# Zeros by transfers, row norms by logarithm and exponential, and an earlier last third of the transposes in a fused transformer kernel

## The edit

The zeros of Qd and Vm are copied by five transfers from a strip of S2 that GpSimd sets to zero at the start; they are issued among the loads of the input. GpSimd's other fills of that kind also move to the start, and the clamp of the table moves to VectorE behind its front steps. A row norm is exp(-0.5 * ln(var + eps)) on ScalarE, in all blocks. The softplus of the gammas and the table load move ahead of the front's steps. The small tiles of the attention's projection are prepared by GpSimd and ScalarE, and only the projection waits for them. In TensorE's step of the attention the last third of the transposes stands ahead of the next scores. Signals of a stage share semaphores with those of the stage before.

```diff
-        def fill_tiles(pool):
+        def zero_tiles(pool):
             g = nc.gpsimd
-            g.memset(Vm[:], 0.0).then_inc(w_gpsimd, 1)
-            g.memset(Qd[:], 0.0).then_inc(w_gpsimd, 1)
+            g.memset(S2[:, P * HALF:], 0.0).then_inc(w_gpsimd, 1)
             g.memset(S2[:, 0:P * HALF], -NEG)
-            g.memset(S2[:, P * HALF:], 0.0)
-            g.memset(causal[:], 0.0)
-            pool.wait_ge(w_gpsimd, 1)
+            g.memset(causal[:], 0.0).then_inc(w_gpsimd, 1)
+
+        def zero_transfer(sp, n):
+            width = 2 * P * HALF
+            flat = Qd[:].rearrange("p u j h q -> p (u j h q)") if n < 2 else Vm[:].rearrange("p u c -> p (u c)")
+            at = width * (n % 2)
+            sp.wait_ge(w_gpsimd, 1)
+            sp.dma_start(flat[:, at:at + width], S2[:, P * HALF:]).then_inc(zeroed, 16)
+            if n == 3:
+                sp.dma_start(flat[:, 2 * width:], S2[:, P * HALF:P * HALF + 2 * (VM_COLS + P) - 2 * width]).then_inc(zeroed, 16)
+
+        def one_columns(pool):
+            g = nc.gpsimd
+            pool.wait_ge(zeroed, 80)
...
             def norm_moments(dve, norm, b, u, rows):
-                st = Steps(dve, norm["moment_steps"], 2, b)
+                st = Steps(dve, norm["moment_steps"], 1, b)
...
-                st.link(last)
-                nc.vector.tensor_scalar(norm["var"][:, u], norm["moments"][:, u, :, 1], norm["eps"], None,
-                                        ALU.add).then_inc(norm["has_var"].sem, 1)
+                last.then_inc(norm["has_var"].sem, 1)
 
             def norm_roots(act, norm, b, u):
                 act.wait_ge(norm["has_var"].sem, norm["has_var"].done(b))
-                nc.scalar.activation(norm["std"][:, u], norm["var"][:, u], ACT.Sqrt).then_inc(norm["has_std"].sem, 1)
+                nc.scalar.activation(norm["log"][:, u], norm["moments"][:, u, :, 1], ACT.Ln,
+                                     bias=norm["eps"]).then_inc(norm["has_rstd"].sem, 1)
+                act.wait_ge(norm["has_rstd"].sem, norm["has_rstd"].event(b, 0, 0))
+                nc.scalar.activation(norm["rstd"][:, u], norm["log"][:, u], ACT.Exp, scale=-0.5).then_inc(norm["has_rstd"].sem, 1)
 
             def norm_apply(dve, norm, b, u, rows, into, signal):
-                st = Steps(dve, norm["apply_steps"], 1 + norm["masked"], b)
-                dve.wait_ge(norm["has_std"].sem, norm["has_std"].done(b))
-                st.link(nc.vector.reciprocal(norm["rstd"][:, u], norm["std"][:, u]))
+                st = Steps(dve, norm["apply_steps"], 1, b)
+                dve.wait_ge(norm["has_rstd"].sem, norm["has_rstd"].done(b))
...
-                    with sp.Fori(0, B // 2) as i:
-                        for u in range(2):
-                            after(sp, "tok", 2 * i + u, 2)
-                            sp.dma_start(chunks[:, u, :], x_chunks[:, bass.ds(2 * i + u, 1), :]
-                                         .rearrange("p b c -> p (b c)")).then_inc(x_landed[u], 16)
+                    for b in range(B):
+                        after(sp, "tok", b, 2)
+                        sp.dma_start(chunks[:, b % 2, :], x_chunks[:, b, :]).then_inc(x_landed[b % 2], 16)
+                        if b % 2 and 0 < b // 2 <= 4:
+                            zero_transfer(sp, b // 2 - 1)
...
+                    a.preload_act_table_set("natural_log_exp_and_others")
+                    soft_logarithms(act)
                     pipeline(act, step, AHEAD, BEHIND)
-                    soft_logarithms(act)
...
+                    zero_tiles(pool)
...
                     pipeline(pool, step, AHEAD, BEHIND)
-                    fill_tiles(pool)
-                    pool.wait_ge(tables_landed, 16)
-                    g.tensor_scalar(tables[:, 0], tables[:, 0], 1e-10, None, ALU.max)
+                    one_columns(pool)
...
                     fold_weights(dve)
                     pipeline(dve, step, AHEAD, BEHIND)
+                    dve.wait_ge(tables_landed, 16)
+                    v.tensor_scalar(tables[:, 0], tables[:, 0], 1e-10, None, ALU.max)
+                    dve.wait_ge(w_gpsimd, 2)
+                    v.tensor_scalar(causal[:, 2 * P - QB:], w("last_key"), -1.0, None, ALU.mult)
                     soft_gammas(dve)
...
                     def projection(b, u):
+                        pe.wait_ge(prepared, 3)
                         pe.wait_ge(o_ready.sem, o_ready.done(b))
...
                             projection(b - 2, u)
+                        if there(-1):
+                            transposes(b - 1, 1 - u, (2,))
                         if there(2):
                             scores(b + 2, u, range(0, 2))
-                        if there(-1):
-                            transposes(b - 1, 1 - u, (2,))
-                    pe.wait_ge(prepared, 3)
                     pipeline(pe, step, AHEAD, BEHIND)
...
-                    act.wait_ge(prepared, 3)
-                    a.preload_act_table_set("natural_log_exp_and_others")
+                    act.wait_ge(prepared, 2)
+                    a.activation(out_wb[0:D], w("out_w"), ACT.Copy)
+                    a.activation(out_wb[D:D + 1], w("out_b")[D:D + 1], ACT.Copy).then_inc(prepared, 1)
                     pipeline(act, step, AHEAD, BEHIND)
+
+                @block.gpsimd
+                def _(pool):
+                    g = nc.gpsimd
+                    g.memset(out_wb[:], 0.0)
+                    g.memset(oT[:], 0.0)
+                    g.memset(Ex[:, :, PACKED:], 0.0).then_inc(prepared, 1)
+                    pool.wait_ge(prepared, 1)
+                    g.memset(oT[D:D + 1], 1.0).then_inc(prepared, 1)
```

More of the change, by code:

```diff
@@ L26 @@
 STEPS_TO_FILL = 2
-STEPS_TO_ABS = 17
-STEPS_TO_FOLDED = 15
+STEPS_TO_ABS = 8
+STEPS_TO_FOLDED = 18
 NEG = -1e30
@@ L174, in layer_stats @@
                 nch, per = 4, B * TT // 4
-                steps_before = sum(2 if m else 2 * nch + 2 for m in layernorms[:-1])
+                steps_before = sum(1 if m else 2 * nch + 1 for m in layernorms[:-1])
                 if on_the_way:
@@ L202, in _ @@
                         v.tensor_scalar(var[:], moments[:, :, 1], eps, None, ALU.add).then_inc(has_var, 1)
-                        dve.wait_ge(has_std, turn + 1)
-                        st.link(v.reciprocal(rstd[:], std[:]))
+                        dve.wait_ge(has_std, 2 * turn + 2)
                         st.link(v.tensor_tensor(
-                            rstd[:].rearrange("p (b t) -> p b t", t=TT), rstd[:].rearrange("p (b t) -> p b t", t=TT),
+                            rstd[:].rearrange("p (b t) -> p b t", t=TT), std[:].rearrange("p (b t) -> p b t", t=TT),
                             bcast(w("pad_mask")[:, None, :], [P, B, TT]), ALU.mult))
@@ L212, in _ @@
                         act.wait_ge(has_var, turn + 1)
-                        nc.scalar.activation(std[:], var[:], ACT.Sqrt).then_inc(has_std, 1)
+                        nc.scalar.activation(std[:], var[:], ACT.Ln).then_inc(has_std, 1)
+                        act.wait_ge(has_std, 2 * turn + 1)
+                        nc.scalar.activation(std[:], std[:], ACT.Exp, scale=-0.5).then_inc(has_std, 1)
         fill_w, fill_x = sb(top, "fill_w", [P, P], BF16), sb(top, "fill_x", [P, 512], BF16)
@@ L228, in build @@
         soft = sb(top, "soft", [P, 4])
+        small_eps = sb(top, "small_eps", [P, 2])
         keep_low, keep_high = sb(top, "keep_low", [P, D]), sb(top, "keep_high", [P, D])
@@ L243, in build @@
         Z_BANK, QK_BANK, V_BANK = 3, 4, 5
-        def fill_tiles(pool):
+        zeroed = sem("tiles_zeroed")
+        def zero_tiles(pool):
             g = nc.gpsimd
-            g.memset(Vm[:], 0.0).then_inc(w_gpsimd, 1)
-            g.memset(Qd[:], 0.0).then_inc(w_gpsimd, 1)
+            g.memset(S2[:, P * HALF:], 0.0).then_inc(w_gpsimd, 1)
             g.memset(S2[:, 0:P * HALF], -NEG)
-            g.memset(S2[:, P * HALF:], 0.0)
-            g.memset(causal[:], 0.0)
-            pool.wait_ge(w_gpsimd, 1)
+            g.memset(causal[:], 0.0).then_inc(w_gpsimd, 1)
[10 more added lines that the diff above has]
+            pool.wait_ge(zeroed, 80)
             for u in range(2):
@@ L264, in fold_weights @@
             assert st.n == STEPS_TO_FILL
+            v.memset(small_eps[:, 0:1], 1e-5)
+            v.memset(small_eps[:, 1:2], 1e-12)
             dve.wait_ge(loaded, 16)
             st.link(v.tensor_tensor(keep_high[:], w("sqrt_beta"), w("sqrt_beta"), ALU.mult))
+            st.step(v.tensor_scalar(soft[:, 0:1], w("gammas"), -1.0, None, ALU.mult))
+            st.step(v.tensor_scalar(soft[:, 2:3], w("gammas"), 0.0, None, ALU.max))
             st.link(v.tensor_scalar(keep_low[:], keep_high[:], -1.0, 1.0, ALU.mult, ALU.add))
             st.link(v.tensor_scalar(keep_high[:], keep_high[:], 1.0, None, ALU.add))
+            at_abs = st.step(v.tensor_tensor(soft[:, 1:2], soft[:, 0:1], w("gammas"), ALU.min))
+            assert at_abs == STEPS_TO_ABS
```

(51 more changed lines are left out.)

## What the kernel has to compute

```python
# tokens
mu = jnp.mean(y, axis=-1, keepdims=True)
var = jnp.mean(jnp.square(y - mu), axis=-1, keepdims=True)
return (y - mu) * jax.lax.rsqrt(var + EPS) * gamma + beta
...
# first attention: its input is a row norm of h
low = low.transpose(0, 2, 1) + conv_b
high = x - low
hid = _layernorm(low + sqrt_beta ** 2 * high + x, ln_w, ln_b)
q, k, v = (proj(q_w, q_b), proj(k_w, k_b), proj(v_w, v_b))
scores = jnp.einsum('bhqd,bhkd->bhqk', q, k) / jnp.sqrt(jnp.float32(dk))
p_ = jax.nn.softmax(jnp.where(mask, scores, -1e+32), axis=-1) * mask
distcum = jnp.cumsum(p_, axis=-1)
disttotal = p_.sum(-1, keepdims=True)
dist = jax.lax.stop_gradient(jnp.sqrt(jnp.clip((disttotal - distcum) * pos, 0.0)))
gamma = -jax.nn.softplus(gammas)[None]
total_effect = jnp.clip(jnp.exp(dist * gamma), 1e-05, 100000.0)
scores = jnp.where(mask, scores * total_effect, -1e+32)
p = jax.nn.softmax(scores, axis=-1)
out = jnp.einsum('bhqk,bhkd->bhqd', p, v)
```

## The kernel as it stood

| | before |
|---|---|
| median of 3 runs | 1107.15 us (1101.98 to 1111.5) |
| profiled execution, its own time | 1097.57 us |
| its span in the profile | 1095.7 us |
| busy: TensorE, VectorE, ScalarE, GpSimd | 814.7, 837.9, 576.9, 123.4 us |
| granted TensorE clock, mean | 0.842 of full speed |
| front block, about | 0 to 145 us |
| attention block, about | 145 to 540 us |
| front step (97.86 to 104.58 us on VectorE) | 6.7 us |
| attention step (303.68 to 326.47 us on VectorE) | 22.8 us |
| ScalarE and VectorE busy in 200 to 500 us | 272.4 and 256.4 of 300 us |
| TensorE busy in 200 to 500 us | 224.0 of 300 us |

### One profiled run, no edit

The page is one execution under the profiler, slowest core; times in us unless marked ns, Lnnn a source line. Parts: engine busy times, 40 slices in busy tenths (PEclk is TensorE's granted clock), DMA queues, the critical chain, the costliest instruction groups (busy, mean ns, idle before and its releaser), DMA issues. The chain is left out here.

```text
span 1095.7 us, 19327 instructions
## 1 busy us (share of the span) xinstructions
PE 814.7 (74%) x5708; PEld 662.6 (60%) x5734; DVE 837.9 (76%) x2874; ACT 576.9 (53%) x1244; POOL 123.4 (11%) x94
## 2 busy tenths in 40 slices
PE   7787454677767777667447988898676868589987
PEld 5676334566766666656425777777455656366765
DVE  5778857998888888884347888888378888577775
ACT  1333147998999899995302333333133333256653
POOL 1111500000000000000001111121044444000000
PEclk8979585888888888886758999999798889689888
DMA  2004000000000000000000000000000000000000
GB/s 59 20 19 156 5 5 6 6 8 5 5 7 7 5 5 6 6 3 3 0 1 1 1 0 0 0 0 1 1 1 0 0 0 2 0 2 0 0 0 39
DMA packets 53612, 10.57 MB, mean 10 GB/s; under 512 B 51009, under 2 KB 53057, under 8 KB 53185
## 3 DMA queue, kind: packets, MB, share of 16 engines
q1 hardware_dynamic: 53568, 10.04, 4.6%
HBM read 6.89 MB, written 1.05 MB: 7 GB/s over the span
## 5 line engine op out<-in xcount | busy, mean ns | idle before, releaser
L686 PE MATMUL psum<-QK,Qd 128*128 (+12 forms) x512 | 108.1, 371 | 32.8 <-DVE top L840 27.2
L686 PEld LDWEIGHTS psum<-QK,Qd 128*128 128x128 f32 x512 | 98.5, 242 | 44.6 <-DVE top L840 28.4
L698 PE MATMUL psum<-W,S 128*128 128x128 f32 x384 | 65.4, 326 | 62.0 <-ACT S L786 54.9
L714 PE MATMUL psum<-PT,Vm 128*128 128x128 f32 (+1 forms) x512 | 94.9, 341 | 18.5 <-ACT PT L795 13.8
L1166 POOL TENSOR_TENSOR Wn<-Wn,winv 128x1024 f32<-128x1024 f32 x16 | 32.0, 2000 | 606.1 <-DVE winv L1204 606.1
L698 PEld LDWEIGHTS psum<-W,S 128*128 128x128 f32 x384 | 55.9, 174 | 68.1 <-ACT S L786 58.8
L714 PEld LDWEIGHTS psum<-PT,Vm 128*128 128x128 f32 x512 | 78.0, 198 | 28.2 <-issue 14.3
L849 DVE TENSOR_TENSOR_SCAN Ex<-tables_sb,Ex 128x2176 f32<-128x2176 f32 x16 | 75.1, 4692 | 24.3 <-ACT Ex L755 24.2
L765 ACT ACTIVATE Ex<-Ex,scale 128x256 f32<-128x256 f32 (+15 forms) x256 | 78.1, 397 | 11.3 <-DVE Ex L859 11.3
L840 DVE CUSTOM_DVE_ANT_0 S<-psum,causal 128x256 f32<-128x256 f32 (+15 forms) x256 | 61.3, 296 | 29.1 <-PE psum L686 21.8
L219 PE MATMUL psum<-fill_x,fill_w 128*128 128x512 bf16 x190 | 73.0, 455 | 12.1 <-SPq L336 9.7
(11 more groups left out here) (303 smaller groups left out, 1920.1 us busy)
## 6 DMA issues: line engine op xcount, KB each, us to landing
tables_sb<-tables SPq DMA_DIRECT2D x1, 2176.0 KB, 8.2
chunks<-x_chunks SPq DMA_DIRECT2D x16, 128.5 KB, 2.1
Qd<-QK SPq DMA_DIRECT2D x128, 8.0 KB
W<-weights SPq DMA_DIRECT2D x1, 1842.0 KB, 12.3
Vm<-V SPq DMA_DIRECT2D x32, 32.0 KB, 2.3
out<-h_all SPq DMA_DIRECT2D x1, 1024.0 KB, 3.8
W<-weights SPq DMA_DIRECT2D x1, 655.5 KB, 4.1
```

Source lines behind the costliest of these rows:

```text
L686: last = t_.matmul(psum[:, (u * NB + n) % 2, at:at + SPAN[j]], Qd[:, u, j].rearrange("p h q -> p (h q)"), QK[:, bass.ds(b * ROWS, SPAN[j]) ...
L698: last = t_.transpose(psum[:, 2 + 2 * ((3 * u + c) % 2) + n // 4, (n % 4) * P:(n % 4 + 1) * P], S2[:, at:at + P], ident)
L714: last = t_.matmul(psum[:, 6 + u, kb * P:ROWS], vm[kb], mine, start=(h == 0 and kb == 0), stop=(h == H - 1 and kb == 0), skip_group_check= ...
```

## On the chip

Faster: a run takes 4.2% less time than it did.

The changed kernel takes 1059.74 us (median of 4 runs, 1058.64 to 1061.08), against 1105.37 us for the kernel before (median of 4 runs, 1101.98 to 1111.5). The ratio is 0.9582, with a 95% interval of 0.9535 to 0.9629. In a second comparison, made together with one of the experiments, it was 1062.1 against 1106.88 us, 0.9609 (0.9569 to 0.9648). The ratios are formed from the fast executions alone, so they are not quite the quotients of the medians. The profiled execution took 1058.64 us, 38.9 us less than that of before (1097.57 us).

What follows compares the result with a forecast made beforehand. VectorE was taken to bound the front step, TensorE soon instead, with ScalarE busiest in the attention. Gains of 14.5 - 2 + 9 + 5 + 8 + 2 = 36.5 us gave 1070 us, range 1050 to 1088.

Steps and rivals of the forecast that it cites:

- The row norms: Front: two instructions leave each of three norms, about 1 us a step; 0.6 us counted, 9 us over 15 steps.
- The step that failed: Front: TensorE, about 6 us busy per step with its filling products, will soon bound instead, so 0.6 us counts.
- the forecast's 6.7 us: Front: the length of the steady step, which VectorE was said to bound.
- VectorE freed of GpSimd's fills and clamp: End of the front: VectorE's reciprocal and mask product last 9.56 and 5.39 us beside GpSimd's work; about 14.5 us go.
- Handover: Before first scores: VectorE's 2.54 us and the scores' 5.40 us waits shrink, about 5 us; the clamp costs VectorE about 2.
- The last third ahead of the scores: Attention: ScalarE stands 24.4 us in 320 us for these transposes; 0.6 of 1.8 us a step kept, 8 over 14 steps.
- The objection that the forecast raised: Attention: next scores, then weighted values and remaining scores, start later, so VectorE gets masks late; only 0.6 of 1.8 us kept.
- The forecast's way to slower: Attention: delayed scores put TensorE on VectorE's loop, steps 3 us longer, 45 us lost against 28 gained; slower by over 1%: 0.02.
- The other row norms: Row norms other than the front's: they give 2 us.

## Afterwards

### Why the prediction was right in the total and wrong in two of its terms

The forecast was 1070 us (range 1050 to 1088), a gain of 36.5 us; 1059.74 us was measured, a gain of 45.6 us between medians and 39 us between the two traced executions. The main cause is that VectorE set the pace of the front, and the change took instructions off it there and took GpSimd's fills and clamp out of its way. The first scores start at 108.8 instead of 148.0 us: with the old row norms alone put back they start at 128.6 us and the kernel takes 1081.24 us, with the fills alone put back at 120.5 us and 1070.37 us.

**The row norms, forecast 9 us, measured about 20.** The step that failed was that TensorE, "about 6 us busy per step", would soon bound the front instead, so that of about 1 us saved per step only 0.6 would count. Both numbers were off. The 6 us of TensorE came from stretches in which its clock was low for part of the time: at full clock (granted clock 1.00) it had 4.7 us of work in a step of 7.02 us, at half clock 6.8 us in a step of 7.22 us. So TensorE had room as long as its clock was up. And the six instructions that left each step (the addition of epsilon and the reciprocal, in each of three norms) took more from VectorE than their 1 us. Over six whole steps VectorE's busy time per step fell from 5.66 to 4.54 us, and its idle time from 1.45 to 1.13 us, as the gaps around those instructions left with them: the step fell from 7.10 to 5.67 us, by 1.4 (the forecast's 6.7 us was that of one step near the end of the front). With the old norms back in the changed kernel, the step is 7.1 us, the first scores start 19.8 us later and the kernel takes 19 to 21.5 us longer. TensorE's granted clock rose with the shorter step, to 0.96 over the front from 0.83, and fell to 0.79 with the old norms back. It is not what shortened the step: steps of the kernel before at 1.00 and at 0.50 differ by 0.2 us, not by 1.4.

**VectorE freed of GpSimd's fills and clamp, forecast 14.5 us.** The mechanism was right. In the kernel before, the reciprocal and the mask product seemed to last 9.56 and 5.39 us. What was held first was the application of the norm ahead of the reciprocal, 9.98 us for the first of its two instructions, and the rows of the second and of the reciprocal began while it was held and ended with it. In the trace the whole stretch from GpSimd's last front step to the last values shrank by 18.0 us. With the old norms put back, but no fills or clamp on GpSimd, the same stretch is 16.2 us instead of 33.1 us. So 16.9 us of the 18.0 came from freeing VectorE, a little more than forecast (TensorE's clock was 0.64 in the 33.1 us and 1.00 in the 16.2 us, which is part of it), and about 1 us from the norms of the last steps. With the fills back behind the front steps the first scores start 11.6 us later and the kernel takes 1070.37 us, 8 to 11 us more. With the clamp back too it is 1069.38 us, as there VectorE got in between two fills: it was held for 6.8 us by the fills and 5.2 us by the clamp. So the 15 us of the kernel before are the sum of a long hold by the fills and one by the clamp, and in the changed kernel putting both back costs about 11.4 us at the first scores, not 14.5.

The Trainium skill's page "SBUF — State Buffer", section "Who interferes with whom", states that a `tensor_scalar` of VectorE in a two-port mode contends with GpSimd, and that an instruction with two inputs in SBUF contends with a GpSimd instruction that reads SBUF, not with one that only writes. The traces agree: a `TENSOR_SCALAR` stood for 10.06 us beside the fills, which only write, and a `TENSOR_TENSOR` for 5.2 us beside the clamp, which reads. VectorE's longest memset beside GpSimd's first fill at the start of the changed kernel took 0.48 us, as in the kernel before.

**Handover, forecast 5 us less 2 us for the clamp on VectorE.** From the last values to the first scores it is 2.3 instead of 5.8 us, a gain of 3.5 us against 3 forecast, with VectorE's clamp of 1.27 us in it. This step was right.

**The last third ahead of the scores, forecast 8 us, measured nothing or a small loss.** The forecast took 22.8 us as the length of an attention step, of which 1.8 us were ScalarE's wait for the third (its 24.4 us in 320 us are 1.7 a step). But steps alternated: 22.75 and 21.64 us, 22.2 on average. With the new order they are 22.15 and 22.24 us, the same average. The objection that the forecast raised and then priced too low came true: the scores start later, VectorE waits 30.1 instead of 12.3 us for them in 260 us, and ScalarE waits 6.0 instead of 0.8 us for the weighted values. ScalarE's wait for the third does fall, from 20.7 to 13.8 us, and is spent elsewhere. With the new order alone the kernel before takes 1.0039 (1.001 to 1.0069) of its time, 1110.04 against 1106.88 us, and its attention 369.5 instead of 365.9 us. With the old order put back, though, the changed kernel takes 1060.2 us and its attention 370.0 us, so the small loss is not shown there. The forecast's way to slower, steps 3 us longer and 1124 us, did not come either.

**The other row norms, forecast 2 us.** From the end of the attention's work on VectorE to the end of the kernel it is 578.8 instead of 581.8 us in the first pair of traces. But it is 578.8 to 583.3 us over six traces with the new norms there, and 581.8 and 589.3 us in the two with the old ones. Whether they gain is not settled, and with it where the 6 us lie by which the medians (45.6 us) differ more than the traces (39 us).

So the total was near partly by luck. To the first scores the forecast had 26.5 us and 39.2 us came, about 11 us more from the norms and 2 us more from the fills and the clamp; from there on it had 10 us and the traces show none, since the order did not give its 8 us. Two errors of opposite sign nearly cancelled.

### What to carry to other kernels

Before naming the engine that will bound a step next, read its busy time from a stretch at full clock and compare the step's length in stretches of either clock; a step that stays the same length is set by another engine. On an engine that works through chains of tiny instructions, count the gap around an instruction as well as its duration when it is taken away: here 1.1 us of work left a step and 0.3 us of gaps with it. And measure a loop over an even number of steps before pricing a wait in it: a wait seen in one step of an alternating pair, with another engine's wait right behind it, is not a gain.

### What the runs showed of the hardware

VectorE can be held through several GpSimd instructions in a row: 10.06 us through all fills in one kernel, 6.8 us through two of them in another that differs only in where the table is clamped. It depends on the instruction that comes along: in the second kernel, while GpSimd's next fill ran for 1.88 us (99.42 to 101.30 us), VectorE's reads of PSUM (0.27 us) and a pair of its row statistics (0.35 us) took their usual time.

Four transfers of 1 MB and a small one within SBUF (4.8 and 4.5 us to land, median) ran beside the front at no cost that shows: the front step is 5.67 us with them and 5.67 us in the kernel without them, and the input's loads land in 2.1 us (median) in both kernels. The rows of the changed kernel's page:

```profile
chunks<-x_chunks SPq DMA_DIRECT2D x16, 128.5 KB, 2.1
Qd<-S SPq DMA_DIRECT2D x2, 1024.0 KB, 4.8
Vm<-S SPq DMA_DIRECT2D x2, 1024.0 KB, 4.5
```

The same 128x2176 clamp took 5.70 us on GpSimd and 1.27 us on VectorE.
